# Second attention: one GpSimd power for both norms, the gathers of batch n+4 directly behind it, z made behind the slots and turned behind the product

## The edit

Seven edits, all in the second layer. (1) The mean and variance of both norms lie in one tile, and one add and one power on four columns serve both; the last two z norms still have their own. (2) The gathers fetch batch n+4 instead of n+3, right behind that power; batches 0 and 1 are fetched up front. (3) The low halves of z move from GpSimd to the start of VectorE's next step. (4) VectorE makes z behind the slots, no longer inside the choice. (5) `pre_norm` comes ahead of x3. (6) TensorE turns z behind the product. (7) The router's weights are prepared in pieces during steps -1 to 2.

```diff
+    def vector_z_low(self, v, n, p):
+        v.wait_ge(self.z_high, n + 1)
+        for t in range(T):
+            ins = v.tensor_tensor(self.zhalf[p][t][:, C:2 * C], self.z[:, t, :], self.zhalf[p][t][:, 0:C], ALU.subtract)
+        ins.then_inc(self.z_low, 1)
...
+        st, both_mv, both_rstd = sb("stats", [P, T, 6]), sb("both_mean_var", [P, 2 * T, 2]), sb("both_rstd", [P, 2 * T])
+        mv, r1 = both_mv[:, 0:T, :], both_rstd[:, 0:T]
+        rt.mv, rt.rstd = both_mv[:, T:2 * T, :], both_rstd[:, T:2 * T]
...
-                def rstd(m):
+                def rstd(m, n):
                     ch = Chain(pool, p1, m * P1)
                     pool.wait_ge(s1_stats, m + 1)
-                    ch.link(pool.tensor_tensor(r1[:], mv[:, :, 1], g["epst"][:, 0:T], ALU.add))
-                    ch.link(pool.tensor_tensor(r1[:], r1[:], g["mhalf"][:, 0:T], ALU.pow))
+                    variances, rstds = mv, r1
+                    if n >= 0:
+                        pool.wait_ge(rt.stats_ready, n + 1)
+                        variances, rstds = both_mv, both_rstd[:]
+                    width = rstds.shape[1]
+                    ch.link(pool.tensor_tensor(rstds, variances[:, :, 1], g["epst"][:, 0:width], ALU.add))
+                    ch.link(pool.tensor_tensor(rstds, rstds, g["mhalf"][:, 0:width], ALU.pow))
                     pool.sem_inc(s1_rstd, 1)
+                    if n >= 0:
+                        pool.sem_inc(rt.rstd_ready, 1)
...
                 def step(n, q):                       # GpSimd
-                    if within(n - 1, B):
-                        rt.pool_rstd(pool, n - 1)
-                    if within(n + 3, B):
-                        fetch(n + 3, 1 - q)
...
-                    if within(n + 2, B):
-                        rstd(n + 2)
+                    if within(n + 2, B):
+                        rstd(n + 2, n - 1)
+                    elif within(n - 1, B):
+                        rt.pool_rstd(pool, n - 1, last - 2)
...
+                    if within(n + 4, B) and n >= -2:
+                        fetch(n + 4, q)
                     if within(n - 2, B):
                         rt.pool_scatter(pool, n - 2, q)
-                    if within(n - 1, B):
-                        rt.pool_z_low(pool, n - 1, 1 - q)
+                fetch(0, 0)
+                fetch(1, 1)
...
                     def beside_choice(i):             # VectorE
                         if front and i < 2:
                             x2_step(n + 2, q, i)
-                        elif tail and i == 2:
-                            rt.vector_z(v, m, XRTile(g["XR"], m))
-                        elif front and i > 2:
-                            x2_step(n + 2, q, i - 1)
+                        elif front and i > 1:
+                            x2_step(n + 2, q, i)
...
+                    if chosen:
+                        rt.vector_z_low(v, n - 2, q)
                     if core:
                         maxima(n)
...
                     if chosen:
                         rt.vector_slots(v, n - 2, q, prefix, beside_slots)
...
+                    if tail:
+                        rt.vector_z(v, m, XRTile(g["XR"], m))
...
+                    if front:
+                        pre_norm(n + 2)
                     if core:
                         x3(n)
-                    if front:
-                        pre_norm(n + 2)
...
+                    if core:                          # TensorE
+                        products(n, q)
                     if tail:
                         pe.wait_ge(p_cols, count(min(n + 1, B) if isinstance(n, int) else n + 1))
                         rt.pe_turn(pe, m, PT[:].rearrange("p (k s) -> p k s", k=KC))
-                    if core:
-                        products(n, q)
```

More of the change, by code:

```diff
@@ L353, in __init__, with pool_rstd @@
         self.chosen_steps = 15 if K == 2 else 9
-    def pool_rstd(self, pool, n):
-        ch = Chain(pool, self.pool_step, n * 2)
+    def pool_rstd(self, pool, n, joined=0):
+        ch = Chain(pool, self.pool_step, (n - joined) * 2)
         pool.wait_ge(self.stats_ready, n + 1)
@@ L1770, in phase_layer1 @@
         wsq, wnorm = sb("wg_squares", [E, 16]), sb("wg_norms", [E, 1])
-        st, mv, r1 = sb("stats", [P, T, 6]), sb("mean_var", [P, T, 2]), sb("rstd", [P, T])
+        st, both_mv, both_rstd = sb("stats", [P, T, 6]), sb("both_mean_var", [P, 2 * T, 2]), sb("both_rstd", [P, 2 * T])
+        mv, r1 = both_mv[:, 0:T, :], both_rstd[:, 0:T]
         xn = sb("x_norm", [P, T, C])
@@ L1878, in rstd @@
                     pool.sem_inc(s1_rstd, 1)
+                    if n >= 0:
+                        pool.sem_inc(rt.rstd_ready, 1)
                     assert ch.n == P1
                 def step(n, q):
-                    if within(n - 1, B):
-                        rt.pool_rstd(pool, n - 1)
-                    if within(n + 3, B):
-                        fetch(n + 3, 1 - q)
-                    if isinstance(n, int) and n == -2:
+                    if within(n + 2, B):
+                        rstd(n + 2, n - 1)
+                    elif within(n - 1, B):
+                        rt.pool_rstd(pool, n - 1, last - 2)
@@ L1887, in step @@
+                    if n == -1:
                         pool.wait_ge(wg_norms, 1)
                         pool.tensor_tensor(wnorm[:], wnorm[:], g["mhalf"][0:E, 0:1], ALU.pow).then_inc(wg_norms, 1)
-                    if within(n + 2, B):
-                        rstd(n + 2)
-                    if isinstance(n, int) and n == FULL_FROM + 1:
+                    if n == FULL_FROM + 1:
                         full_table.pool_iotas(pool)
                         table.pool_iotas(pool)
+                    if within(n + 4, B) and n >= -2:
+                        fetch(n + 4, q)
@@ L1905, in tile @@
                     tile_step(s, s % 4, False)
-                rt.pool_rstd(pool, last - 1)
-                rt.pool_rstd(pool, last)
+                rt.pool_rstd(pool, last - 1, last - 2)
+                rt.pool_rstd(pool, last, last - 2)
                 rt.pool_scatter(pool, last - 2, 1)
@@ L2034, in router_norms, with router_scaled @@
                     return ch
-                def router_joint(ch):
+                def router_scaled(ch):
                     v.wait_ge(wg_norms, 2)
@@ L2039, in router_joint, with router_cols @@
                     v.sem_inc(consts_ready, 1)
+                def router_cols(ch):
                     v.wait_ge(wg_turned, 1)
@@ L2042, in router_joint @@
                     v.sem_inc(consts_ready, 1)
+                def router_joint(ch):
                     v.wait_ge(wg_turned, 2)
@@ L2113, in step @@
                     tabled = n == FULL_FROM + 3
+                    if n == 2:
+                        router_joint(chains["router"])
                     def beside_choice(i):
@@ L2137, in step @@
                     if front:
-                        x2_step(n + 2, q, 6)
                         x2_mean_var()
@@ L2158, in step @@
                         chains["router"] = router_norms()
-                    if isinstance(n, int) and n == -2:
-                        router_joint(chains["router"])
+                    if n == -1:
+                        router_scaled(chains["router"])
+                    if n == 1:
+                        router_cols(chains["router"])
                 for n in range(-4, last):
@@ L2185, in beside_table @@
                         tile(8 + i // 9)
+                rt.vector_z_low(v, last - 2, 1)
                 maxima(last)
@@ L2223, in join_weights, with router_turn, router_join @@
                     ins.then_inc(joined, 1)
-                def router():
+                def router_turn():
                     pe.wait_ge(consts_ready, 1)
                     pe.transpose(R[0:16, 0:E], wg1[:], ident[0:E, 0:E]).then_inc(wg_turned, 1)
+                def router_join():
                     pe.wait_ge(consts_ready, 2)
@@ L2231, in router @@
                     ins.then_inc(wg_turned, 1)
-                    pe.wait_ge(consts_ready, 3)
                 def turn(m, p):
@@ L2294, in step @@
                     if isinstance(n, int) and n == -1:
-                        router()
                         pe.wait_ge(joint_ready, 2)
+                    if isinstance(n, int) and n == 2:
+                        pe.wait_ge(consts_ready, 3)
                     if within(n - 2, B):
@@ L2310, in step @@
                         rt.pe_turn(pe, m, PT[:].rearrange("p (k s) -> p k s", k=KC))
-                    if core:
-                        products(n, q)
+                    if isinstance(n, int) and n == 0:
+                        router_turn()
+                    if isinstance(n, int) and n == 1:
+                        router_join()
                 logits, prefix = R[:, 0:T * E].rearrange("p (t e) -> p t e", t=T), R[:, 128:128 + (T + 1) * E].rearrange("p (t e) -> p t e", t=T + 1)
```

## The computation

```python
x = x + tanh(g_ffn[0]) * L0_ffn(layernorm(x))            # "x2": its two chosen expert rows are gathered here
x = x + tanh(g_xattn[1]) * L1_xattn(layernorm(x), ctx_768, ctx_768)   # "x3"
x = x + tanh(g_ffn[1]) * L1_ffn(layernorm(x))            # z = layernorm(x)

def L1_xattn(query, key, value, Wq, bq, Wk, bk, Wv, bv):
    q, k, v = query @ Wq + bq, key @ Wk + bk, value @ Wv + bv
    return softmax(q @ k.T) @ v
def L1_ffn(h, w_red, wg, W1, b1, W2, b2):
    logits = (h @ w_red) @ (wg / max(norm(wg), 1e-4)).T
    gates = softmax(logits); score, idx = max(gates), argmax(gates)   # one expert of 8
    return (gelu(h @ W1[idx] + b1[idx]) @ W2[idx] + b2[idx]) * score
```

## Baseline

| | |
|---|---|
| median of 3 runs | 1166.01 us (1164.07 to 1169.62) |
| profiled execution, own time | 1164.57 us |
| its span | 1162.7 us |
| PE, DVE, ACT, POOL busy over the span | 88%, 62%, 51%, 41% |
| steady part of the second attention | about 847.9 to 978.0 us, ten steps |
| mean granted TensorE clock | 0.968 of full |

### Its profile

How to read it: one execution, slowest core, us unless ns; L and a number is a source line. 1 busy time by engine, 2 the same in 40 slices (tenths; PEclk the granted TensorE clock), 3 DMA queues, 4 the chain that set the end, 5 groups by cost and what they waited for, 6 DMA issues and landing times. The chain is left out here.

```text
span 1162.7 us, 29174 instructions
## 1 busy us (share of the span) xinstructions
PE 1025.7 (88%) x7991; PEld 806.6 (69%) x7992; DVE 724.4 (62%) x2316; ACT 598.0 (51%) x1358; POOL 480.8 (41%) x590
## 2 busy tenths in 40 slices
PE   1899999999999996999999999985887878778996
PEld 1688777777777774777777777764666666555774
DVE  4567787878877774634444444333688787656564
ACT  2566666666666663434544544431544444454553
POOL 2445666665666542300000000005577776245554
PEclk9799999999999998999999999996999999898999
DMA  4112222211122112444444443324563332237542
GB/s 142 34 38 79 90 75 81 68 60 63 60 84 76 55 49 69 128 127 127 127 126 126 128 126 99 86 61 139 186 199 122 105 114 85 77 99 195 122 119 56
DMA packets 153546, 116.34 MB, mean 100 GB/s; under 512 B 87696, under 2 KB 141250, under 8 KB 153219
## 3 DMA queue, kind: packets, MB, share of 16 engines
q1 hardware_dynamic: 113234, 59.03, 18.8%
q10 hardware_dynamic: 29664, 27.05, 7.7%
q0 software_dynamic: 10576, 29.41, 7.5%
HBM read 51.82 MB, written 45.92 MB: 84 GB/s over the span
## 5 line engine op out<-in xcount | busy, mean ns | idle before, releaser
L1341 PE MATMUL a_out<-a_v_ones,a_probs 128*128 128x65 f32 x1024 | 138.6, 279 | 0.0
L1341 PEld LDWEIGHTS a_out<-a_v_ones,a_probs 128*128 128x128 f32 x1024 | 124.9, 192 | 14.5 <-issue 14.5
L523 POOL DMA_INDIRECT z_rows<-r_z_halves,r_slot_idx x96 | 95.9, 999 | 77.7 <-DVEq L505 42.4
L1865 POOL IOTA a_first_numbers<- 128x2 int32 x1 | 0.1, 130 | 298.1 <-POOLq L72 298.1
L908 ACT ACTIVATE a_probs<-a_scores,a_latent_bias,a_k_scales 128x256 f32<-128x256 f32 x128 | 65.3, 561 | 94.3 <-PE a_scores L1327 72.0
L1646 PE MATMUL a_front<-w_high,e_z_cols 128*128 (+1 forms) x416 | 89.0, 316 | 7.2 <-DMA e_z_cols<-z_rows 6.9
L1646 PE MATMUL a_scores<-w_high,e_z_cols 128*128 (+1 forms) x408 | 86.5, 314 | 1.6 <-DMA e_z_cols<-z_rows 1.6
L1666 PE MATMUL a_out<-w_high,e_hidden_high 128*128 (+3 forms) x309 | 84.5, 274 | 2.6 <-DVE e_hidden_low L1743 1.8
L1666 PE MATMUL a_out<-w_high,e_hidden_low 128*128 (+3 forms) x309 | 84.2, 272 | 0.0
L1666 PE MATMUL a_out<-w_low,e_hidden_high 128*128 (+3 forms) x309 | 84.1, 272 | 0.0
L827 POOL TENSOR_TENSOR a_k_scales<-a_square_sums,minus_half 128x16 f32<-128x16 f32 x16 | 46.4, 2902 | 81.5 <-DVEq L1083 81.5
(11 more groups left out here) (399 smaller groups left out, 3140.6 us busy)
## 6 DMA issues: line engine op xcount, KB each, us to landing
y_rows<-e_y_rows ACTq DMA_DIRECT2D x103, 128.0 KB, 1.7
w_stage<-in_v ACTq DMA_DIRECT2D x64, 128.0 KB, 2.4
w_stage_first<-in_w SPq DMA_DIRECT2D x18, 352.0 KB, 2.9
a_ctx_in<-in_ctx SPq DMA_DIRECT2D x32, 192.0 KB, 3.0
e_token_rows<-z_rows ACTq DMA_DIRECT2D x39, 129.0 KB, 2.2
z_rows<-padding_rows SPq DMA_DIRECT2D x16, 257.0 KB, 4.5
residual<-in_x SPq DMA_DIRECT2D x16, 256.0 KB, 2.9
z_rows<-r_z_halves SPq DMA_DIRECT2D x16, 256.0 KB, 2.2
```

The costliest lines, as they stand in the source:

```text
L523: pool.indirect_dma_start(self.rows, bass.IndirectOffsetOnAxis(ap=self.idx[p][:, k, t:t + 1], axis=0), self.zrow[p][:, t, :], None).then_i ...
L1341: ins = pe.matmul(O[t][:, h * (D + 1):(h + 1) * (D + 1)], pm[x][:, jt, t * P:(t + 1) * P], va[p][:, jt, h, :], start=i + x == 0, stop=i + ...
```

## A guess before measuring

GpSimd's 13.0 us steps were to give way to a VectorE and TensorE loop of about 12.0 us, some 9.5 us over ten steps; 1166.0 - 9 = 1157 us, between 1151 and 1163.5.

## On the chip

The kernel now needs 0.69% more time.

| | before | after |
|---|---|---|
| median | 1166.62 us (6 runs, 1164.07 to 1171.42) | 1174.99 us (6 runs, 1172.88 to 1177.77) |
| profiled execution, own time | 1164.57 us | 1177.77 us |
| its span | 1162.7 us | 1175.9 us |
| mean granted TensorE clock | 0.968 | 0.957 |

The changed kernel takes 1.0069 of the time before, 95% interval 1.005 to 1.0088: some 8 us more, where 9 less were forecast.

The account below looks back on a forecast made before the run.

Parts of the forecast that it names:

- 9.5 forecast: Second attention's ten steady steps: 12.0 us each instead of 13.0, some 9.5 us less in all.
- GpSimd binds the steps of 13.0 us, and won't any more: Second attention's ten steady steps: GpSimd works 12.97 us without waiting for another engine; relieved, the bound passes to VectorE and TensorE.
- The joined root takes one root and its pause off, 1.8 us, and leaves GpSimd 9.6 us of work: GpSimd's steady step: 1.65 us of low halves and some 1.8 us of root and pause go, leaving about 9.6 us.
- VectorE has 10.4 us of work a step and idles 1.5 us, mostly waiting for logits, so a step takes 12.0 us: Steady step: VectorE's 2.5 us idle loses the 1.00 us z-root wait; 10.4 us work remains, step about 12.0 us.
- Only ten steps are touched: Gain counted over ten steady steps, some 9.5 us; last steps gain little or lose a few tenths, expert work starts earlier.
- The router leaves TensorE's path, a few tenths gained: Start of the second attention: gains a few tenths of a us as the router leaves TensorE's path.
- The named risk: TensorE waits for z and its clock falls: Late z stalls TensorE each step; half clock would cost 2.7 us, step 14.7, kernel about 1183 us; slower given 0.07.
- VectorE takes the low halves for 0.75 us and gets 0.8 back: VectorE's steady step: two 256-column subtractions add about 0.75 us; small operations no longer beside GpSimd's subtraction save about 0.8.

## Review

### Why the prediction was wrong

The changed kernel took 1174.99 us against 1166.62 before, 8 us more, where 1157 had been forecast. The main cause is the late z. The change makes z behind the slots and has TensorE turn it ahead of the next scores, which closes a ring through three engines in every step from the first choice on: projections with that of the values, copy and exponentials, slots, z, turn of z, scores, turns, projections. One round takes 12.2 us, and TensorE stands idle 1.7 us of it in front of z. Opening the ring at either of two links took a tenth off the steady steps: with the turn of z behind the scores nine of them took 103.6 us and the kernel 1164.1 us, with the exponentials of the choice ahead of the copy 103.0 and 1160.0 us, where nine steps of the changed kernel took 114.5.

Against the kernel before, the profile of the changed kernel gains 2.9 us in the ten steady steps, of 9.5 forecast. It loses 5.8 us in the four steps ahead of them, 1.7 in the last step, and 4.4 behind the stage. The 5.8 us are explained below. The last step is of the ring as well: 13.5 us in the changed kernel, 11.3 and 11.8 with the ring opened, 11.7 before. The 4.4 us stay open.

Point by point:

- *GpSimd binds the steps of 13.0 us, and won't any more.* Right. In the changed kernel it waited 2.1 us and more in every steady step for VectorE. When only the low halves of z left GpSimd and nothing else changed, the kernel took 1158.0 us, ratio 0.9883 (0.9836 to 0.993): the relief alone is worth the forecast gain.
- *The joined root takes one root and its pause off, 1.8 us, and leaves GpSimd 9.6 us of work.* Somewhat too much: 10.1 us are left, as the power on four columns takes 1.04 us where two columns take 0.72, and a pause of 0.3 us stands where the second root was. The joined root also couples two norms. It starts when the mean and variance of the x2 formed beside the choice are there, so z can't be made as early in the choice as before. In the step shown the root ended at 900.93 us and z began at 902.33, behind the slots: 8.6 us behind the start of the step's maxima, where before it was 4.2. So its place in VectorE's program puts z late, and with another place the root would still allow it only 1.4 us sooner; with the exponentials ahead z does wait for it, 0.3 us a step. No run separated the two.
- *VectorE has 10.4 us of work a step and idles 1.5 us, mostly waiting for logits, so a step takes 12.0 us.* This step failed. The work was right, 10.1 us. But the idle time of before was carried over instead of following z through the program, and it measured 2.6 us: a wait of 0.84 us for the exponentials, which stand behind ScalarE's copy, was put at nothing, and waits for logits came to 0.5. What sets the step is the ring, 12.2 us at the full clock; with stretches at half the clock in some steps, ten steps took 127.1 us, 12.7 each. The sum was loose as well: 10.4 and 1.5 are 11.9, which over ten steps is 11 us and not 9.5.
- *Only ten steps are touched.* This failed too; the steps ahead of them were put at nothing. They ran in 11.0 to 11.7 us before, below GpSimd's 13.0: in the first of them GpSimd still waited 5.9 us for VectorE, and its first scatter starts only in step 2, at 845.5 us. With the change three of them took 13.0 to 14.4 us, and all four 5.8 us more. The first of the three grew by 2.0 us through the router, the other two by 4.4 through the wait for z, with the clock lower in one. With the ring opened alone the four steps still took 51.2 us (exponentials ahead) or 54.0 (turn behind the scores), with the router up front alone 48.1, with both 44.1, against 45.4 before.
- *The router leaves TensorE's path, a few tenths gained.* The start did gain 0.4 us. But its joining now stands at the end of step 1 ahead of the next scores and waited 2.0 us for VectorE. With the router's weights prepared up front again, that step took 10.45 us instead of 12.96, and the kernel 1168.2 us.
- *The named risk: TensorE waits for z and its clock falls.* The wait came, and in some steps so did the clock. But a half clock over all of it (14.7 us a step) did not: the mean over the ten steps is 0.97, as before. There the loss came mostly from the wait itself. The risk was priced at 1183 us for the worst form and given 7 in 100, and the milder form, the ring alone, was not worked out.
- *VectorE takes the low halves for 0.75 us and gets 0.8 back.* Two subtractions took 0.73 us, and the small comparison that ran beside GpSimd's subtraction before fell from 0.64 to 0.17 us. The Trainium skill, in "SBUF — State Buffer", section "SBUF: two separate sides", says that VectorE and GpSimd share one pair of ports, held for a whole instruction, and counts among what contends for it a VectorE operation with two inputs there beside a GpSimd operation that reads it. The trace of the kernel before agrees: that comparison has two inputs, and it ended at 901.64 us, when GpSimd's subtraction had just ended at 901.60. VectorE's load is not the main cause: with the low halves back on GpSimd the kernel took 1171.5 us, ratio 1.0016 against 1.0069, and its steady steps stayed at 12.3 to 13.3 us. Those two ratios do differ, so some of the loss may be VectorE's load; the steps don't show where.

With both faults mended, exponentials ahead and the router up front, the changed kernel took 1153.6 us, ratio 0.9899 (0.9874 to 0.9924), where the forecast amounts to 0.992. So the relief of GpSimd was sized about right, and the order of z and of the router took it back. From the first maxima to the last that kernel's profile is 17.2 us shorter than the one before, and 5.8 longer behind them.

What stays open: behind the last maxima the profile after is 4.4 us longer (165.9 against 161.5 us), in one execution each. The padding rows that go ahead of the last tiles start 1.6 us later, and the first transposing load behind them takes 4.90 us instead of 3.55. Kernels that gained over the stage show a long end too (164.0 us with the turn behind the scores, 167.3 with both faults mended), and so does the kernel before with nothing but its low halves moved (164.6), so it isn't the ring, and it wasn't isolated. The 3.5 us by which the medians differ when the low halves return to GpSimd isn't found in that profile's steps either. And the gathers of batch n+4 and the norm ahead of x3 were never undone by themselves; their share, if any, isn't known.

### What to carry to other kernels

When the engine that binds is relieved, follow one item round all engines in the new program order before taking credit: if a result is made later than it was and another engine's queue has independent work behind its consumer, the step becomes the length of that ring, whatever the busy shares say. Joining two small operations into one also joins what they wait for; the later of the two inputs sets both. And a fault can hide behind another: in the early steps opening the ring gained nothing in the profile until the router's wait was gone as well. Last, check the steps in which the relieved engine didn't bind: they show what the rest of the pipeline can do, here 11.0 to 11.7 us, which is what an idle-time sum of 12.0 should have been held against.

### What the runs showed of the hardware

A power on GpSimd grew with its columns even when tiny: 0.72 us for 128x2 and 1.04 us for 128x4.

TensorE's clock fell in some steps and not in others that look the same. Two steps of the changed kernel, each an idle stretch in front of z and the work behind it. The columns are the stretch and its length in us; busy us (and instructions) of TensorE, its weight loads, VectorE, ScalarE and GpSimd; then granted clock, DMA share and GB/s:

```profile
899.70:903.20 3.50, 1.87 (x10) 1.33 (x9) 2.33 (x15) 0.67 (x2) 2.18 (x3) 1.00 0.35 116
903.20:906.40 3.20, 3.19 (x22) 2.93 (x23) 2.91 (x11) 1.73 (x4) 2.59 (x3) 1.00 0.36 99
911.90:915.40 3.50, 1.87 (x10) 1.31 (x8) 2.33 (x15) 0.67 (x2) 2.20 (x3) 1.00 0.39 123
915.40:919.90 4.50, 4.46 (x18) 3.74 (x19) 3.66 (x11) 1.73 (x4) 3.55 (x4) 0.68 0.32 94
```

TensorE was busy 1.87 us of 3.50 both times. Behind the first the granted clock stayed at 1.00 (2.4 GHz); behind the second it was 0.68, part of the stretch at the lower level of 1.2 GHz. The scores took 2.81 us instead of 1.73 in the chain of waits, and from projections to projections it was 14.1 us instead of 12.2. With the turn of z behind the scores, 1.91 us of work in 4.30 us in front of the joining of the router's weights was followed by 6.8 us at 0.51 and a step of 17.9 us; in the changed kernel the like wait, of 1.98 us, was followed by scores of 2.00 us. The kernel before has such falls too: TensorE was busy 4.53 us of 5.80, and the 3.6 us behind that ran at 0.53. The Trainium skill, in "TensorE: Matmul & The Clock Gate", Part 1, has it that the throttled state is the default and that activity releases it. The traces agree in that the clock fell behind stretches in which TensorE was partly idle; it did not fall behind each of them.
